# Twelve attention heads as one stream of 300 slots, with the next head's preparation between the slots

## The edit

The attention is written as 300 slots in a row. Slot g holds the scores of one 250 by 250 block and the values of the block three slots earlier. Between them are placed half a tile of the next head's maxima (625 keys, 20 of every 25 slots), in the first 24 slots of a pair the next pair's queries and keys (half a job in two of four slots), and two turns of the pair before. Queries and keys have two buffers; scores have three PSUM banks instead of five. The low parts of queries and keys are taken by VectorE from PSUM, and ScalarE writes the high part twice in place of an fp32 copy and VectorE's copy. Two heads of a pair are worked through one after the other, not by turns. The reciprocal and the scaling of an output are one instruction each for two tiles. The first queries and keys come before the values, and the first head's maxima between the value tiles. The projection of the first five pairs is made in one go, with sums over five blocks in PSUM, between the slots of the last pair, and the last pair's after the slots. The turned outputs lie where the sum lay, so the normalized rows are stored to DRAM and loaded back before the last pair; VectorE waits for that load at the last pair's first slot. The loops are written out.

```diff
 UNIT = 3
+SLOTS = 50
+LAG = 3
+SCORE_BANKS = 3
...
+def max_buffer_jobs(j, s):
+    if j < 0:
+        return [("max", 0, s // 2, s % 2)] if s < 20 else [("rows", 0, s - 20)] if s < 22 else []
+    half, i = divmod(s, 25)
+    head = 2 * j + 1 + half
+    found = []
+    if head < HEADS:
+        if i < 20:
+            found.append(("max", head, i // 2, i % 2))
+        elif i in (21, 22):
+            found.append(("rows", head, i - 21))
+    if j and s in (5, 6):
+        found.append(("turn", j - 1, s - 5))
+    return found
...
         hT_hi = sb("hT_hi", [128, 7, N], F16)
         hT_lo = sb("hT_lo", [128, 7, N], F16)
         hT_hi_flat, hT_lo_flat = (t[:, :, :].rearrange("p k n -> p (k n)") for t in (hT_hi, hT_lo))
+        ot = ExitStack()
...
+        q_a = sb("q_a", [128, 2, 2, N], F16, at)
+        k_a = sb("k_a", [128, 2, 2, N], F16, at)
...
+            proj_pieces.append(piece(a["w_proj"][0:640, 384 * c:384 * (c + 1)].rearrange("(k p) n -> p k n", p=128),
+                                     5, 384, "pa_full", NT * (c + 1)))
+        proj_pieces.append(piece(a["w_proj"][640:768, :].rearrange("(k p) n -> p k n", p=128), 1, D, "pr_full", 2 * NT))
         expert_weights = {"m0": (a["wi"], a["wo"]), "m1": (a["w1"], a["w2"])}
...
+        def chunk_of(job):
+            j, i = divmod(job, 6)
+            c0, w = NODE_COLS[i % 3]
+            return j, 1 - i // 3, c0, w, (5, 3, 4)[i % 3] if j == 0 else 5, j % 2
...
+            def move(job, hh):
+                j, which, c0, w, bank, buf = chunk_of(job)
+                part = slice(64 * hh, 64 * hh + 64)
+                other = slice(64 - 64 * hh, 128 - 64 * hh)
+                hi, again = (q_a[part], q_a[other]) if which == 0 else (k_a[part], k_b[part])
+                act.wait_ge(sem("qk_full"), job + 1)
+                b = qk_bias[part, 6 * which + j:6 * which + j + 1]
+                act.activation(hi[:, buf, hh, c0:c0 + w], ps[part, bank, 0:w], ACT.Identity, bias=b)
+                act.activation(again[:, buf, hh, c0:c0 + w], ps[part, bank, 0:w], ACT.Identity, bias=b
+                               ).then_inc(sem("qk_moved"), 1)
...
+            for i in range(2 * NT):
+                c, m = divmod(i, NT)
+                act.wait_ge(sem("v_biased"), i + 1)
+                act.activation(v_parts[:TP, m, 6 * c:6 * c + 6, 0:HD],
+                               p32_flat[:TP, 384 * (i % 2):384 * (i % 2 + 1)].rearrange("p (h d) -> p h d", d=HD),
+                               ACT.Copy).then_inc(sem("v_high"), 1)
...
             for j in range(HEADS // 2):
-                for h2 in range(2):
+                for s in range(SLOTS):
+                    g = SLOTS * j + s
+                    if j + 1 < HEADS // 2 and s < 24 and s % 4 >= 2:
+                        move(6 * (j + 1) + s // 4, s % 4 - 2)
+                    p = ps[:TP, g % SCORE_BANKS, 0:2 * QC]
+                    act.wait_ge(sem("s_full"), g + 1)
+                    if g >= KEEP:
+                        act.wait_ge(sem("pv_part"), g - KEEP + 1)
+                    act.activation(p_hi[:TP, g % KEEP, :, 0:QC], p.rearrange("p (a b) -> p a b", b=QC),
+                                   ACT.Exp, scale=HD ** -0.5).then_inc(sem("p_high"), 1)
+                    if g >= 4:
+                        act.wait_ge(sem("p_low"), g - 3)
+                    act.activation(p32[:TP, g % 4, :], p, ACT.Exp, scale=HD ** -0.5).then_inc(sem("exp_done"), 1)
+                    for job in max_buffer_jobs(j, s):
+                        if job[0] == "rows":
+                            set_rows(job)
+                        elif job[0] == "turn":
+                            turn_high(job)
+                if j == HEADS // 2 - 2:
+                    for h in range(2):
+                        act.dma_start(second_back[:TP, 5 * h:5 * h + 5, :],
+                                      xn_dram[5 * h * TP:(5 * h + 5) * TP, :].rearrange("(t p) d -> p t d", p=TP)
+                                      ).then_inc(sem("xn_back"), 16)
...
+            def move_low(job, hh):
+                j, which, c0, w, bank, buf = chunk_of(job)
+                part = slice(64 * hh, 64 * hh + 64)
+                other = slice(64 - 64 * hh, 128 - 64 * hh)
+                lo = q_b[part, buf, hh, c0:c0 + w] if which == 0 else k_a[other, buf, hh, c0:c0 + w]
+                dve.wait_ge(sem("qk_moved"), 2 * job + hh + 1)
+                ins = dve.scalar_tensor_tensor(lo, ps[part, bank, 0:w], qk_bias[part, 6 * which + j:6 * which + j + 1],
+                                               (q_a, k_a)[which][part, buf, hh, c0:c0 + w], ALU.add, ALU.subtract)
+                if hh:
+                    ins.then_inc(sem("qk_parts"), 1)
+            def take_max(job):
+                _, head, t, half = job
+                dve.wait_ge(sem("max_full"), MAX_BUFFER[job] + 1)
+                dve.reduce_max(half_max[:TP, head % 2, t, half:half + 1],
+                               ps[:TP, 6:8, :].rearrange("p a b -> p (a b)")[:, 0:625], AX_X
+                               ).then_inc(sem("max_free"), 1)
+                if t == NT - 1 and half:
+                    dve.wait_ge(sem("max_free"), MAX_BUFFER[job] + 1)
+                    dve.tensor_tensor(row_max[:TP, head % 2, :], half_max[:TP, head % 2, :, 0:1].rearrange("p t o -> p (t o)"),
+                                      half_max[:TP, head % 2, :, 1:2].rearrange("p t o -> p (t o)"), ALU.max
+                                      ).then_inc(sem("max_ready"), 1)
...
+            for i in range(2 * NT):
+                c, m = divmod(i, NT)
+                dve.wait_ge(sem("v_full"), i + 1)
+                v32 = p32_flat[:TP, 384 * (i % 2):384 * (i % 2 + 1)]
+                if i >= 2:
+                    dve.wait_ge(sem("v_low"), i - 1)
+                dve.tensor_tensor(v32, ps[:TP, i % 2, 0:384], bias_b[:TP, 384 * c:384 * (c + 1)], ALU.add
+                                  ).then_inc(sem("v_biased"), 1)
+                take_max(*max_buffer_jobs(-1, i))
+                dve.wait_ge(sem("v_high"), i + 1)
+                dve.tensor_tensor(v_parts[:TP, m, 6 * c:6 * c + 6, HD + 1:129], v32.rearrange("p (h d) -> p h d", d=HD),
+                                  v_parts[:TP, m, 6 * c:6 * c + 6, 0:HD], ALU.subtract).then_inc(sem("v_low"), 1)
...
+            def add_proj(i):
+                c, m = divmod(i, NT)
+                av = second_back[:TP, m, 384 * c:384 * (c + 1)]
+                dve.wait_ge(sem("pa_full"), i + 1)
+                dve.tensor_tensor(av, ps[:TP, 5, 0:384], av, ALU.add).then_inc(sem("pa_free"), 1)
+            dve.wait_ge(sem("xn_out"), 16)
             for j in range(HEADS // 2):
+                for s in range(SLOTS):
+                    g = SLOTS * j + s
+                    for job in max_buffer_jobs(j, s):
+                        if job[0] == "max":
+                            take_max(job)
+                        elif job[0] == "turn":
+                            turn_low(job)
+                    if g >= 8 and (g - 8) % 5 == 0:
+                        o_out((g - 8) // 5)
+                    if j + 1 < HEADS // 2:
+                        if s < 24 and s % 4 >= 2:
+                            move_low(6 * (j + 1) + s // 4, s % 4 - 2)
+                    elif s < NT:
+                        if s == 0:
+                            dve.wait_ge(sem("bias_in"), 16 * 6)
+                            dve.wait_ge(sem("xn_back"), 32)
+                        dve.tensor_tensor(second_back[:TP, s, :], second_back[:TP, s, :], bias_b[:TP, 0:D], ALU.add
+                                          ).then_inc(sem("pb_added"), 1)
+                    elif s % 2 == 0:
+                        if s == NT:
+                            dve.wait_ge(sem("pb_added"), NT)
+                        add_proj((s - NT) // 2)
+                    dve.wait_ge(sem("exp_done"), g + 1)
+                    dve.tensor_tensor(p_lo[:TP, g % KEEP, :, 0:QC], p32[:TP, g % 4, :].rearrange("p (a b) -> p a b", b=QC),
+                                      p_hi[:TP, g % KEEP, :, 0:QC], ALU.subtract).then_inc(sem("p_low"), 1)
+            o_out(59)
+            for q in range(2):
+                turn_low(("turn", HEADS // 2 - 1, q))
+            dve.wait_ge(sem("pa_free"), 2 * NT)
+            for i in range(2 * NT):
+                m, c = divmod(i, 2)
+                dve.wait_ge(sem("pr_full"), i + 1)
+                dve.tensor_tensor(acc[:TP, m, 384 * c:384 * (c + 1)], ps[:TP, i % 3, 0:384],
+                                  second_back[:TP, m, 384 * c:384 * (c + 1)], ALU.add).then_inc(sem("pr_free"), 1)
...
+            def queries_keys(job, ks):
+                j, which, c0, w, bank, _ = chunk_of(job)
+                wh, wl = weights(qk_pieces[j])
+                if 0 in ks:
+                    if j:
+                        pe.wait_ge(sem("qk_parts"), job)
+                    elif job >= 3:
+                        pe.wait_ge(sem("qk_parts"), job - 2)
```

(210 more changed lines are left out.)

211 lines of the change are left out of this document (32 added, 179 removed).

## What the kernel has to compute

```python
xn = _layernorm(x, norm1_w, norm1_b)
qkv = (xn @ qkv_w.T + qkv_b).reshape(Bx, Nx, 3, H, hd).transpose(2, 0, 3, 1, 4)
q, k, v = (qkv[0], qkv[1], qkv[2])
attn = jax.nn.softmax(jnp.einsum('bhqd,bhkd->bhqk', q, k) * scale, axis=-1)
o = jnp.einsum('bhqk,bhkd->bqhd', attn, v).reshape(Bx, Nx, C)
x = x + (o @ proj_w.T + proj_b)
```

## The kernel as it stood

| | |
|---|---|
| device time, median of 3 | 4214.81 us (4214.13 to 4215.45) |
| span of the profiled execution | 4209.4 us |
| TensorE matmul busy | 3083.7 us (73%) |
| VectorE busy | 1730.0 us (41%) |
| ScalarE busy | 821.8 us (20%) |

### Profiler output for the unedited kernel

How to read it: one execution, slowest core, us unless ns; L and a number is a source line. 1 busy time by engine, 2 the same in 40 slices (tenths; PEclk the granted TensorE clock), 3 DMA queues, 4 the chain that set the end, 5 groups by cost and what they waited for, 6 DMA issues and landing times. The chain is left out here.

```text
span 4209.4 us, 67024 instructions
## 1 busy us (share of the span) xinstructions
PE 3083.7 (73%) x22117; PEld 2312.3 (55%) x22118; DVE 1730.0 (41%) x3346; ACT 821.8 (20%) x1587; POOL 830.6 (20%) x567
## 2 busy tenths in 40 slices
PE   4397009986999999999996572837878887763882
PEld 2265005554777888878885461735545655552671
DVE  8321018851112111121115654255667567675442
ACT  0111001100001000010000241101534654342450
POOL 2777770000000111110102521000000000002220
PEclk9998559998999999999998595968788988775995
DMA  3012010001000000000001362010000000003543
GB/s 92 6 33 79 1 18 15 0 22 43 13 13 17 26 27 24 12 26 23 23 12 40 115 204 89 12 55 15 4 12 12 1 12 12 12 23 108 173 141 123
DMA packets 86240, 177.47 MB, mean 42 GB/s; under 512 B 16744, under 2 KB 58198, under 8 KB 84628
## 3 DMA queue, kind: packets, MB, share of 16 engines
q1 hardware_dynamic: 52802, 94.84, 7.1%
q0 software_dynamic: 18400, 36.02, 3.4%
q10 hardware_dynamic: 14926, 45.12, 2.8%
HBM read 135.66 MB, written 39.90 MB: 42 GB/s over the span
## 5 line engine op out<-in xcount | busy, mean ns | idle before, releaser
L1415 PE MATMUL ps<-y_hi,adj 125*125 125x384 f16 (+1 forms) x1800 | 605.8, 337 | 75.9 <-DMA y_lo<-early_products 49.8
L1353 PE MATMUL ps<-whi,hT_hi 128*125 128x384 f16 (+1 forms) x1840 | 618.6, 336 | 35.9 <-DVEq L1167 13.9
L1354 PE MATMUL ps<-wlo,hT_hi 128*125 128x384 f16 (+1 forms) x1840 | 618.0, 336 | 0.0
L1355 PE MATMUL ps<-whi,hT_lo 128*125 128x384 f16 (+1 forms) x1840 | 617.6, 336 | 0.0
L1416 PE MATMUL ps<-y_lo,adj 125*125 125x384 f16 (+1 forms) x1800 | 604.8, 337 | 0.0
L397 POOL CAST whi<-wraw 128x2304 f16<-128x2304 f32 (+4 forms) x37 | 73.5, 1986 | 2013.2 <-PE ps L1355 1911.1
L413 POOL DMA_INDIRECT edge_slots<-packed,addr x320 | 387.5, 1211 | 168.3 <-issue 117.7
L950 DVE SCALAR_TENSOR_TENSOR acc<-ps,inv_cnt,acc 125x384 f32 (+1 forms) x180 | 115.1, 640 | 579.5 <-PE ps L1416 579.5
L1415 PEld LDWEIGHTS ps<-y_hi,adj 125*125 x1800 | 247.1, 137 | 145.6 <-issue 82.0
L1353 PEld LDWEIGHTS ps<-whi,hT_hi 128*125 x1840 | 252.6, 137 | 102.3 <-issue 38.6
L542 ACT ACTIVATE y_hi<-ps 125x384 f32 (+1 forms) x150 | 75.3, 502 | 1159.0 <-PE ps L1355 1159.0
(11 more groups left out here) (273 smaller groups left out, 5834.4 us busy)
## 6 DMA issues: line engine op xcount, KB each, us to landing
wraw<-in_rel SPq DMA_DIRECT2D x6, 1568.0 KB, 7.5
wraw<-in_wi SPq DMA_DIRECT2D x8, 1152.0 KB, 5.6
w_raw<-in_wo SPq DMA_DIRECT2D x8, 1152.0 KB, 8.5
wraw<-in_w SPq DMA_DIRECT2D x8, 1152.0 KB, 5.8
w_raw<-in_w SPq DMA_DIRECT2D x8, 1152.0 KB, 8.1
wraw<-in_rel SPq DMA_DIRECT2D x6, 1344.0 KB, 6.1
token_rows<-packed_rows SPq DMA_DIRECT2D x20, 375.0 KB
first_back<-moe_m ACTq DMA_DIRECT2D x4, 1875.0 KB
```

What stands on the lines that cost most here:

```text
L1353: pe.matmul(p, xh, wh, start=first, stop=False)
L1354: pe.matmul(p, xh, wl, start=False, stop=False)
L1355: return pe.matmul(p, xl, wh, start=False, stop=last)
L1415: pe.matmul(ps[:TP, 2 + u, 0:Oc], x, y_hi[:TP, s, 0:Oc], start=(s == 0), stop=False)
```

## Expected

A pair was taken as bounded by TensorE (about 73 us) and VectorE (76 us), coupled slot by slot, at 93 us; 200 + 10 - 30 = 180 us less, taken as 175, gave 4040 us, range 3985 to 4095.

## Timing with the edit

The kernel now needs 3.1% less time.

The kernel takes 4079.37 us (median of four, 4076.47 to 4083.38) against 4214.47 us before: a ratio of 0.9685, 95% interval 0.9671 to 0.9698, 135 us less. The profiled execution spans 4081.6 us, 127.8 us less than the one before.

The account below looks back on a forecast made before the run.

Parts of the forecast that it names:

- a share for the coupling: In a pair: one buffer of maxima and bursts of queries and keys couple TensorE (73 us) and VectorE (76 us), giving 93 us.
- The gain of 40 us a pair: In the first five pairs: 93 us a pair expected instead of 133.4 us, 200 us less over five pairs.
- The turns of the pair before: In the pairs' slots: turns counted within TensorE's about 73 us and VectorE's 76 us a pair.
- The last pair: At the end of attention: projection matmuls (50 us) and the reload wait make 140 us instead of 110, 30 us back.
- The reload: Before the last pair: VectorE's wait for the reload, about 15 us.
- The step ahead of the first slot: Before the slots: first maxima go beneath the values, first slot about 92 us after the start instead of 102, 10 us less.
- The strongest rival: In the pairs: thinner work keeps TensorE's clock at 0.5, 146 us a pair, about 4310 us; chance of slower 0.03.

## Afterwards

### Why the prediction was right

It said 4040 us, 3985 to 4095; the kernel takes 4079 us. Direction and mechanism were right, the gain was put at 175 us and is 135 us.

The main cause of the gain: the preparation of the next heads runs beneath the scores of this one. A pair of heads took 133.4 us as a chain of stages and takes 98 us as a stream, with nearly the same work: the same 22117 matmuls, and 1691 us of VectorE over the whole kernel instead of 1730. TensorE's busy time falls from 3084 to 3000 us with the same matmuls, as the granted clock in the pairs rose from 0.84 to 0.96; the longest stretch at 0.50 before, the 32 us of maxima in a pair, had VectorE busy for 28.3 us, so the clock by itself can have cost little there (argued from that row, not tried). Put back into stretches of their own, the maxima cost 264 us and the queries and keys 122 us. That speaks against the rival that the gain came from cheaper work, by which the maxima in one stretch would have cost under 60 us. These two are not shares of the 135 us: the new kernel has one PSUM buffer for the maxima and one for the queries and keys where the old one had two of each, so it needs the overlap more than the old one did, and part of both costs is that missing buffer. Both together were not tried, nor were the cheaper low parts and the projection summed in PSUM each alone.

That the engines bind each other slot by slot was right. The pair was put at 93 us from TensorE's 73 us and VectorE's 76 us and a share for the coupling, for which no row stood. The one pair that has no turn to do takes 93.3 us, and that the two numbers meet is partly luck: the forecast counted turns in, and this pair also loses 2.3 us to a collision with GpSimd that the forecast did not have (VectorE's subtraction took 2.94 us instead of 0.68). By the profile the busy times of a pair are 83 us of TensorE, 78 us of VectorE and 69 us of ScalarE, against 73, 76 and 64 us in the forecast. TensorE's 10 us are not all work: a matmul's record is longer than its step (0.34 us against 0.175 us), and each short burst ends with such a tail. In the slots with maxima alone VectorE is the limit (1.38 us a slot; 0.39 us more work in each gave 0.39 us more time); in the slots with queries and keys it is mostly TensorE (31.5 us of matmuls less gave 26 us), and about half of VectorE's added work showed there too (21 us of 39).

The gain of 40 us a pair was the first term mis-sized, 200 us for five pairs where 177 us were measured. The turns of the pair before were counted as work (about 2 us) and not as a chain: transposes on TensorE, copy on ScalarE, subtraction on VectorE, each with the one PSUM buffer that the maxima need. The pairs that have them take 4 to 6 us more than the one that has none. Moved to slots without maxima, VectorE's idle before each fell from 1.6 us to 0.5 us or less and a pair took 95.7 us; the whole kernel took 6 us less, which is within its noise.

The last pair was the second: 140 us were forecast, 176 us measured. The reload was put at 15 us without a row behind it. It took 30.1 us of VectorE's time, 3750 KB at 125 GB/s, and the other engines soon stood idle behind it: ScalarE did six more exponentials. Issued 23 slots earlier it costs little, and the kernel takes 4046.86 us, 0.9618 of the kernel before instead of 0.9685, which is 28 us less. The other 144 us of that pair are 124 us of slots and 20 us of tail. The slots with projection matmuls in them take 4.5 us for two (VectorE's additions start at 3584.36 and 3588.86 us). The forecast had 125 us for slots and tail together and did not say how they divide, so which of the two it had too short stays open.

The step ahead of the first slot was right: 10 us less were forecast and found.

The strongest rival, that thinner work would hold TensorE's clock at 0.50 and give 4310 us, did not come about: the granted clock in the five pairs is 0.96. TensorE is busy 417 of 490 us there. The rival's condition does arise when the maxima of this kernel are put back into a stretch of their own: 0.50 in a stretch where TensorE is busy 13.5 of 27 us. Interleaving gave TensorE something to do in VectorE's time. The Trainium skill, TensorE: Matmul & The Clock Gate, Part 1, says that the clock follows how busy TensorE has been of late, at 1.2 or 2.4 GHz; these two stretches agree. The same page of the Trainium skill also gives the step between neighbours at full clock as columns over 2.4 GHz and 2.5 ns, 175.8 ns for 416 columns; the trace has 0.17 to 0.18 us. The profile's busy share alone does not tell which level is granted: in the maxima of the kernel before the clock was 0.50 with TensorE busy for 25.8 of 32 us.

### What to carry to other kernels

When stages of one iteration leave an engine idle by turns, adding the busy times of each engine over an iteration (73, 76 and 64 us by the forecast here) says what a stream could reach at best, and the chains that pass one single buffer say how far it stays from it: 98 us here. Count any job that crosses three engines at the length of its chain, and put it where that buffer is idle. If a rewrite spills something to DRAM, issue the load as soon as its place is free, not where it is needed: here that alone is 28 us, as much as a fifth of the gain.

### What the runs showed of the hardware

A subtraction of VectorE with two SBUF inputs took 0.68 us as a rule and 2.93 to 3.99 us once in each of the five pairs (3005, 3105, 3202, 3299 and 3398 us), each time beside GpSimd's subtraction that splits the next weights (3.1 to 3.8 us, both inputs in SBUF). It ends about half a us after GpSimd does. Together that is 13 us of VectorE's time. Before the change the longest of the 300 was 0.68 us, since GpSimd then split the weights while VectorE reduced maxima from PSUM, and those were not stretched. The Trainium skill, SBUF — State Buffer, SBUF: two separate sides, says that such a VectorE operation and a GpSimd operation that reads SBUF take a shared pair of ports as an exclusive lock, and the later one waits in full; the trace agrees, 3.99 us beside 3.83 us. That these 13 us shorten the kernel if they go was not tried.

The reload moved 3750 KB in about 31 us, 125 GB/s, while loads of weights of 1152 KB land in 5.6 us, 211 GB/s on the way and 384 GB/s at their height (2744 to 2746 us). Busy compute engines made no difference: issued earlier, beside the slots, it moved 126 GB/s. Nor did other transfers: 125 GB/s is all that the core moved then. What differs in the trace is the share of the DMA engines at work. It stays at 0.32 to 0.33 of the 16 through the reload, in both runs, which is about five of them (an estimate from that share), and so it does while the same rows are stored (0.32 at 127 GB/s, 2858 to 2872 us); the weight load reaches all 16. The reload goes to 125 partitions and the weights to 128; that this sets the number of engines no run shows.

The reload's issue as two transfers kept ScalarE's queue for 5.3 to 5.7 us, of which the first transfer took 0.28 us and the second the rest, and ScalarE was idle for 4.3 us of it in the kernel after. With the early issue it was idle for 4.4 us, but 3.5 us of that it was idle at this slot without an issue too. The store of the same 3750 KB as one transfer took 0.28 us to issue.
